# Two normalisations: the reciprocal deviation stays in PSUM and VectorE multiplies with it there, in place of GpSimd from SBUF

## The chip, the core and the metric

The kernel runs on one core of a Trainium2 chip. A core has five engines with a program each: TensorE (PE in the profile, its weight loads PEld), VectorE (DVE), ScalarE (ACT), GpSimd (POOL) and SyncE (SP), which here only issues DMAs. They are ordered by semaphores alone: an instruction waits until a counter has a value, and everything behind it on its engine waits with it. The metric is the device time of one execution in microseconds.

## The reference

Thirty-two images of 64 channels and 56 x 56 points pass through a group normalisation, a 3 x 3 convolution with the signs of its weights, attention within each image, and a layer of eight experts. Both of the later parts begin with a normalisation over the channels of each point, which is where the change is made:

```python
def _ln_t(v, eps=1e-05):
    m = jnp.mean(v, axis=-1, keepdims=True)
    s = jnp.var(v, axis=-1, keepdims=True)
    return (v - m) / jnp.sqrt(s + eps)
...
x = x + _L0_conv_ref(_gn(x), L0_conv_weight)
t = _to_tokens(x)
t = t + _L1_attn_ref(_ln_t(t), L1_attn_W_q, L1_attn_W_k, L1_attn_W_v, L1_attn_W_o, L1_attn_b_o)
t = t + _L1_ffn_ref(_ln_t(t), L1_ffn_Wr, L1_ffn_br, L1_ffn_W1, ...)
```

Attention is over 3136 points with 64 channels and 32 wide queries, keys and values; it adds its normalised input to its result. The experts' gate uses the mean over the 32 images of the second normalisation's result.

## The kernel before, in words

The kernel has two phases. The first (lines 277 to 850) does everything up to the second normalisation, image by image; the second (from line 1024 on) applies the experts. The change is in the first.

An image passes four stages: `normalize` (group statistics, and the image written as two half-precision parts into `pad`), `prepare` (convolution, first normalisation, projections to queries, keys and values), `attend` (maxima of the scores, scores, exponentials, value matmuls, output projection) and `norms` (second normalisation). The program is a pipeline of slots: in each slot one image is in each of the four stages, so four images are worked on at once. The order inside a slot is a table of numbers, `timeline` (lines 133 to 182), in which 192 places, one for each of an image's 8 x 24 score matmuls, are the scale. Each piece of work has a place on it (`PREPARE_AT`, `NORMS_AT`, ...), and all engines walk the sorted table (`walk`, line 245), ScalarE and GpSimd with a lag of 0.28 places and VectorE with 0.06 on some entries. `max_places` (line 108) spreads the 175 maxima of an image over the slot by a weight of work per piece (`WORK`) and `BALANCE`. Every engine executes its pieces strictly in that order.

Points are packed: the 128 partitions hold 64 channels of two halves of the image, and each normalisation is done in four pieces of 392 columns (`CH = 4`, `CW = 392`). For a piece q the first normalisation does this:

- TensorE multiplies `tres` with a centring matrix into the PSUM bank `xb` (`mean`, L823); ScalarE writes the square into `sq` and a copy into `xn` (L685, L686). The copy frees the bank.
- TensorE averages the squares into `xb` (`var`, L828). ScalarE takes Ln with the epsilon into `rstd` in SBUF (L692), which frees the bank, and then Exp with scale -0.5 in place in SBUF (L694): the reciprocal deviation.
- GpSimd multiplies `xn` with `rstd` (L491) and then adds `tres` into `base` (L493), which attention's result is added to later. TensorE projects `xn` to queries and keys (`proj`, L835).

The second normalisation is the same on `t2` (L801, L726, L727, L805, L732, L734, L497); behind its last piece GpSimd issues a DMA that adds `xn2` to the running sum `feat` (L501), and SyncE stores `t2` and `xn2` (L429, L430).

There is one bank `xb`. The convolution, means, variances, the group statistics, the value projection (L847) and attention's output projection with its divide (L795, L637, L640) use it in turn; the semaphore `x_used` counts the uses that ended, and TensorE waits for the count of all uses before. Three banks rotate for the maxima and the query and key projections (`m_bank`, `MB = 3`), three for the scores.

Behind the projections ScalarE writes a half-precision part into `parts` (L700) and VectorE the remainder (L615). SyncE then issues seven DMAs that spread `parts` into `qs` and `ks` (`spread`, L423 and L426), for which the image's first maximum matmul (L762) waits. Maxima of four blocks of 128 queries become a row: VectorE reduces and transposes (L578, L581), ScalarE splits it (L661, L663), GpSimd takes the remainder (L487), and SyncE issues eight small DMAs (four for the last block) into `qs` (`row`, L418), which the scores need. GpSimd's main work is to add the exponentials of three blocks (`sum`, L479, L482), for which the value matmuls wait (L778, L780).

Of the kernel before, what the change touches and what calls it, by code (L numbers as in the profile page):

```python
# [23 lines left out]
P = 128  # L24
# [8 lines left out]
CH = 4  # L33
# [44 lines left out]
SUM_LAG, APPLY_LAG, REST_LAG = 3.01, 2.05, 0.7  # L78
GATHER_AFTER, PROJECT_AFTER, DEN_AFTER, DIVIDE_AFTER, DIVIDE_STEP = 0.35, 2.81, 0.96, 2.2, 1.0
STATS_AT, STATS_STEP, PAD_AT, PAD_STEP = 75.86, 2.7, 118.84, 17.71  # L80
PREPARE_AT = (1.65, 5.68, 7.39, 10.01, 13.79, 15.48, 17.59, 27.42, 30.81, 34.37, 37.44, 41.12)
NORMS_AT = (73.7, 77.39, 80.61, 83.14, 85.52, 88.63, 98.33, 105.76)
PROJ_AT, SPREAD_AFTER = 4.69, 1.85
VALUES_AT = (47.28, 57.77)
BORDER, LAST_MAX = 56.34, 0.52
ROW_AFTER = (0.96, 1.94, 3.2, 3.46)
FETCH_AT, STORE_AT = 53.27, 142.64
# [8 lines left out]
def beside_visit(at):  # L96
# [7 lines left out]
        "var": (0.0, 0.66), "proj": (0.48, 0.5), "values": (1.8, 1.0)}  # L104
MAX_WORK, BALANCE = (0.53, 0.19), 0.6
# [27 lines left out]
def timeline(lag, ahead=AHEAD, before=AHEAD, border=BORDER):  # L133
# [19 lines left out]
    for n, (kind, q) in enumerate((("mean", 0), ("mean", 1), ("var", 0), ("mean", 2), ("var", 1), ("mean", 3), ("var", 2), ("var", 3))):  # L153
        order.append((NORMS_AT[n] + lag, "norms", kind, (q,)))
        if kind == "var":
            order.append((NORMS_AT[n] + APPLY_LAG, "norms", "apply", (q,)))
    order += [(STATS_AT + STATS_STEP * m, "normalize", "stats", (m,)) for m in range(MC)]
# [34 lines left out]
def rows_needed(c):  # L192
# [5 lines left out]
           ("attend", "project"), ("norms", "project"), ("norms", "mean"), ("norms", "var"))  # L198

# [45 lines left out]
def walk(engine, images, lag, step):  # L245
# [5 lines left out]
    def slot(order, normalize, prepare, attend, norms):  # L251
# [12 lines left out]
        for _, stage, kind, args in order:  # L264
            if stages[stage] is not None:
                x_use = x_uses.get((stage, "project", args[:1]) if kind in ("den", "divide") else (stage, kind, args))
# [10 lines left out]
def attention_phase(nc, images, x, conv_w, w_q, w_k, w_v, w_o, b_o, ident_in, block_in, pair_in, t2_dram, x2_dram, ident, feat, xin, experts):  # L277
# [5 lines left out]
    with ctx:  # L283
# [22 lines left out]
        sq, rstd = sb("sq", [P, 2, CW]), sb("rstd", [P, 2, CW])  # L306
# [22 lines left out]
        def held(c, k):  # L329
# [6 lines left out]
        sq2, rstd2 = sb("sq2", [P, 2, CW]), sb("rstd2", [P, 2, CW])  # L336
# [12 lines left out]
        x_used = sem("x_used")  # L349
        conv_done, mean_done, sq_ready, var_done, rstd_ready, xn_ready, base_ready = (  # L350
            sem(n) for n in ("conv_done", "mean_done", "sq_ready", "var_done", "rstd_ready", "xn_ready", "base_ready"))
# [917 lines left out]
```

## Time and profile before

| | |
|---|---|
| median of 3 runs | 6533.35 us (6526.57 to 6533.87) |
| the profiled execution | 6536.22 us, its span 6534.4 us |
| busy, TensorE | 6258.1 us (96%) |
| busy, GpSimd | 4787.0 us (73%) |
| busy, ScalarE | 4471.5 us (68%) |
| busy, VectorE | 4436.4 us (68%) |
| mean granted TensorE clock | 0.988 of full |

The span is the time from the first to the last instruction on the core. A busy TensorE is not one at its peak, as the ends of its matmuls are modelled and matmuls overlap; short stalls stand between the starts of its matmuls. The first phase fills about the first 5440 us of the span, the second the rest. Times in the rows below are counted from the start of the span.

### The profile page before, as it was taken

What the parts mean: (1) busy time and instruction counts of PE and PEld (TensorE: products, weight loads), DVE (VectorE), ACT (ScalarE), POOL (GpSimd) and SP (SyncE); (2) the same over time, 40 slices, a digit from 0 to 9 for tenths busy, and PEclk for the clock granted to TensorE, in tenths of its full rate; (3) what the DMA queues carried; (4) which work ended last, traced back from release to release, by engine and by line L of the source; (5) the groups of instructions that cost most, each with busy time, mean ns of one, the idle gap of its engine ahead of it and who ended that gap; (6) DMA issues with size and microseconds to landing.
All of it is one profiled execution on the core that took longest, in us unless ns stands there. A gap on an engine that the chain in (4) does not pass through costs nothing. (4 is left out here: it accounts for less than half of the span.)

```text
span 6534.4 us, 130832 instructions
## 1 busy us (share of the span) xinstructions
PE 6258.1 (96%) x50614; PEld 2411.2 (37%) x50614; DVE 4436.4 (68%) x8406; ACT 4471.5 (68%) x10256; POOL 4787.0 (73%) x3347
## 2 busy tenths in 40 slices
PE   5999999999999999999999999999999998999999
PEld 1333333333333333333333333333333333444443
DVE  5877677777777777777777777777777634666665
ACT  1677777777777777777777777777777774666665
POOL 2788888888888888888888888888888882333322
PEclk7999999999999999999999999999999998999999
DMA  2111111111111111111111111111111012444443
GB/s 40 23 38 38 38 38 38 38 38 38 38 38 38 38 36 37 37 36 38 36 38 38 38 38 38 38 38 38 38 38 38 23 33 76 105 105 107 107 104 92
DMA packets 299465, 312.53 MB, mean 48 GB/s; under 512 B 217192, under 2 KB 274928, under 8 KB 294752
## 3 DMA queue, kind: packets, MB, share of 16 engines
q1 hardware_dynamic: 281952, 252.77, 16.6%
q0 software_dynamic: 16896, 51.40, 3.9%
q8 instruction: 403, 6.60, 0.4%
q14 instruction: 214, 1.75, 0.1%
HBM read 162.23 MB, written 77.18 MB: 37 GB/s over the span
## 5 line engine op out<-in xcount | busy, mean ns | idle before, releaser
L572 DVE TENSOR_REDUCE part_max<-bank 128x1 f32<-128x448 f32 x5600 | 3177.7, 616 | 971.9 <-PE bank L762 950.4
L705 ACT ACTIVATE probs<-bank 128x392 f32<-128x392 f32 x6400 | 2755.1, 501 | 1063.8 <-PE bank L769 1053.6
L479 POOL TENSOR_TENSOR psum<-probs 128x784 f32<-128x784 f32 x1024 | 1912.9, 1868 | 274.0 <-ACT probs L705 261.5
L762 PE MATMUL bank<-ks,qs 96*128 96x448 f16 x5600 | 2008.4, 359 | 91.6 <-DMA ks<-parts 54.5
L769 PE MATMUL bank<-qs,ks 98*128 98x392 f16 x6400 | 1978.2, 332 | 69.4 <-ACT probs L705 56.6
L482 POOL TENSOR_TENSOR psum<-psum,probs 128x784 f32<-128x784 f32 x1024 | 1896.8, 1852 | 148.9 <-POOL psum L479 3.0
L778 PE MATMUL bank<-probs,vs 128*32 128x392 f32 x12288 | 1562.0, 500 | 3.4 <-POOL psum L482 3.4
L780 PE MATMUL bank<-psum,ones 128*32 128x392 f32 x4096 | 1548.4, 501 | 0.0
L762 PEld LDWEIGHTS bank<-ks,qs 96*128 96x128 f16 x5600 | 544.7, 97 | 1292.5 <-DVE part_max L572 610.3
L769 PEld LDWEIGHTS bank<-qs,ks 98*128 98x128 f16 x6400 | 615.6, 98 | 866.5 <-ACT probs L705 557.5
L1090 ACT ACTIVATE h<-l_bank,xin 128x392 f32<-128x392 f32 x1024 | 637.7, 673 | 415.4 <-PE l_bank L1184 415.4
L1139 DVE SCALAR_TENSOR_TENSOR h<-l_bank,xin,gate_w 128x784 f32<-128x784 f32 x512 | 529.3, 1034 | 413.1 <-PE l_bank L1195 413.1
L778 PEld LDWEIGHTS bank<-probs,vs 128*32 128x32 f32 x12288 | 408.0, 109 | 712.2 <-issue 692.0
L1035 POOL DMA_DIRECT2D out_dram<-fin x256 | 185.7, 730 | 527.7 <-DVE fin L1133 523.5
L1195 PE MATMUL l_bank<-h,xin 64*64 64x392 f32 x4096 | 455.8, 515 | 0.5 <-DVE h L1139 0.5
L1184 PE MATMUL l_bank<-xs,xin 64*64 64x392 f32 x4096 | 431.3, 491 | 1.4 <-ACT h L1090 0.8
L1208 PE MATMUL even_bank<-h,xin 64*64 64x392 f32 x2048 | 422.4, 489 | 0.5 <-DVE h L1139 0.5
L1208 PE MATMUL odd_bank<-h,xin 64*64 64x392 f32 x2048 | 422.4, 489 | 0.0
L780 PEld LDWEIGHTS bank<-psum,ones 128*32 128x32 f32 x4096 | 367.3, 109 | 0.0
L491 POOL TENSOR_TENSOR xn<-xn,rstd 128x392 f32<-128x392 f32 x128 | 130.4, 1018 | 300.3 <-ACT rstd L694 300.3
L1071 POOL TENSOR_TENSOR res<-res,bias_w 128x392 f32<-128x392 f32 x128 | 129.4, 1011 | 251.9 <-DMA res<-t_dram 222.7
L711 ACT ACTIVATE osb<-bank 128x392 f32<-128x392 f32 x256 | 127.1, 496 | 270.5 <-PE bank L786 270.5
(152 smaller groups left out, 5413.4 us busy)
## 6 DMA issues: line engine op xcount, KB each, us to landing
xin<-in_x_dram SPq DMA_DIRECT2D x64, 784.0 KB, 8.4
xs<-x_dram SPq DMA_DIRECT2D x512, 98.0 KB, 2.5
xpk<-in_x_dram SPq DMA_DIRECT2D x64, 392.0 KB, 12.7
feat<-xn POOLq DMA_DIRECT2D x32, 784.0 KB, 5.8
t_dram<-t SPq DMA_DIRECT2D x32, 784.0 KB, 3.4
x_dram<-xn SPq DMA_DIRECT2D x32, 784.0 KB, 4.9
res<-t_dram SPq DMA_DIRECT2D x256, 98.0 KB, 2.7
out_dram<-fin POOLq DMA_DIRECT2D x256, 98.0 KB, 2.8
```

Of the source, the lines that this page charges most:

```text
L479: gp.tensor_tensor(into, one, two, ALU.add).then_inc(sum_part, 1)
L482: gp.tensor_tensor(into, into, three, ALU.add).then_inc(sum_ready, 1)
L572: v.tensor_reduce(part_max[:, b, m:m + 1], m_bank[place.bank()][:, 0:MW], AX.X, ALU.max).then_inc(m_used, 1)
L705: s.activation(probs[:, held(c, k), :], s_bank[n % 3][:, 0:2 * QW], ACT.Exp, scale=scale).then_inc(p_ready, 1)
L762: mm(m_bank[place.bank()][:, 0:MW], qs[par][0:KS, b * P:(b + 1) * P], ks[par][0:KS, m * MW:(m + 1) * MW], start=True, stop=True).then_inc( ...
L769: mm(s_bank[(c * KB + k) % 3][:, 0:2 * QW], ks[par][0:KS + 2, k * P:(k + 1) * P], qs[par][0:KS + 2, c * 2 * QW:(c + 1) * 2 * QW], start=Tr ...
L778: mm(o_bank[n * U:(n + 1) * U, 0:2 * QW], vs[par][:, GROUP * r + n, :], probs[:, held(c, GROUP * r + n), :], start=r == 0, stop=False)
L780: mm(o_bank[GROUP * U:P, 0:2 * QW], ones[:], psum[:, (c * ROUNDS + r) % SUMS, :], start=r == 0, stop=False)
L1090: s.activation(h1[:, u.n % 2, j, :], l1_bank[(2 * u.n + j) % 3][:, 0:CW], ACT.Relu, bias=tmp["c1"][:, at:at + 1], scale=tmp["s1"][:, at:at ...
L1139: v.scalar_tensor_tensor(h2[:, u.n % 2, :, :], l2_bank[:, :, 0:CW], tmp["n2"][:, u.e:u.e + 1], gate_w[:, u.piece % 2, u.e:u.e + 1, :].broa ...
L1195: last = mm(l2_bank[to, half, 0:CW], par.w2f[rows, u.e * 2 + which, :], h1[rows, u.n % 2, side, :], start=True, stop=True)
L1208: last = mm(bank[j * C:(j + 1) * C, 0:CW], par.w3f[rows, u.e, :], h2[rows, u.n % 2, j, :], start=u.e == 0, stop=u.e == EP - 1)
```

## The change

The reciprocal deviation is no longer written to SBUF. ScalarE takes Ln in place in the PSUM bank `xb`, and Exp in place there too; the tiles `rstd` and `rstd2` are gone. VectorE, which can read PSUM, multiplies `xn` with the bank, and this product, not Ln, now counts the use of `xb` as ended (`x_used`). The projections, `base`, the store and the sum into `feat` wait for that count (`x_behind` gives its number) in place of `xn_ready` and `xn2_ready`. GpSimd keeps the addition into `base`, as a piece of its own (`base`), and the DMA into `feat` (`feat`).

With it the table of numbers is another one: places of the means, variances and convolutions shift by up to 1.2, the first value projection by one visit of the value matmuls, and the maxima are spread anew.

```diff
-SUM_LAG, APPLY_LAG, REST_LAG = 3.01, 2.05, 0.7
+BASE_LAG, FEAT_LAG = 1.02, 4.71
+SUM_LAG, APPLY_LAG, REST_LAG = 3.01, 1.07, 3.91
...
-MAX_WORK, BALANCE = (0.53, 0.19), 0.6
+        "var": (0.0, 0.66), "apply": (0.48, 0.0), "proj": (0.48, 0.5), "values": (1.8, 1.0)}
+MAX_WORK, BALANCE = (0.53, 0.19), 0.54
...
+            order.append((at + APPLY_LAG + BASE_LAG, "prepare", "base", (q,)))
...
+def x_behind(stage, kind, args):
+
+    if kind in ("den", "divide"):
+        return stage, "project", args[:1]
+    if kind in ("base", "proj"):
+        return stage, "var", args[:1]
+    if kind in ("feat", "store"):
+        return stage, "var", (CH - 1,)
+    return stage, kind, args
...
-                        sp.wait_ge(xn_ready, im.count(CH, 0))
+                        sp.wait_ge(base_ready, im.count(CH, 0))
                         fetch(sp, n)
...
-                    elif (stage, kind) == ("prepare", "apply"):
+                    elif kind == "base":
                         q, = a
-                        gp.wait_ge(rstd_ready, im.count(CH, q + 1))
-                        gp.tensor_tensor(piece(xn, q), piece(xn, q), rstd[:, q % 2, :], ALU.mult).then_inc(xn_ready, 1)
-                        gp.wait_ge(xn_ready, im.count(CH, q + 1))
+                        gp.wait_ge(x_used, place.x(place.x_use + 1))
                         gp.tensor_tensor(piece(base[:, im.parity, :], q), piece(tres, q), piece(xn, q), ALU.add).then_inc(base_ready, 1)
...
+                    elif kind == "feat":
+                        gp.wait_ge(x_used, place.x(place.x_use + 1))
+                        wait(gp, feat_ready, im.count(16, 0))
+                        gp.dma_start(feat[:, 0:HALF], xn2[:], accum_op=ALU.add).then_inc(feat_ready, 16)
...
+                    elif kind == "apply":
+                        q, = a
+                        if stage == "prepare":
+                            dve.wait_ge(rstd_ready, im.count(CH, q + 1))
+                            v.tensor_tensor(piece(xn, q), piece(xn, q), xb[:, 0:CW], ALU.mult).then_inc(x_used, 1)
+                        else:
+                            dve.wait_ge(rstd2_ready, im.count(CH, q + 1))
+                            v.tensor_tensor(piece(xn2, q), piece(xn2, q), xb[:, 0:CW], ALU.mult).then_inc(x_used, 1)
...
-                            if q >= 2:
-                                act.wait_ge(xn_ready, im.count(CH, q - 1))
                             act.wait_ge(var_done, im.count(CH, q + 1))
-                            s.activation(rstd[:, q % 2, :], xb[:, 0:CW], ACT.Ln, bias=eps5[:]).then_inc(x_used, 1)
-                            act.wait_ge(x_used, place.x(place.x_use + 1))
-                            s.activation(rstd[:, q % 2, :], rstd[:, q % 2, :], ACT.Exp, scale=-0.5).then_inc(rstd_ready, 1)
+                            s.activation(xb[:, 0:CW], xb[:, 0:CW], ACT.Ln, bias=eps5[:]).then_inc(log_ready, 1)
+                            act.wait_ge(log_ready, im.count(CH, q + 1))
+                            s.activation(xb[:, 0:CW], xb[:, 0:CW], ACT.Exp, scale=-0.5).then_inc(rstd_ready, 1)
...
                         if h == 0:
-                            pe.wait_ge(xn_ready, im.count(CH, q + 1))
+                            pe.wait_ge(x_used, place.x(place.x_use + 1))
```

Three places of a steady slot in the order of instructions follow. Lines after L80 have other numbers in the changed kernel: L762, L769 and L835 become L775, L782 and L848, L801 and L805 become L814 and L818, L795 becomes L808; L572, L578, L581 and L615 become L581, L587, L590 and L632.

TensorE in the second normalisation, before, from the first piece's variance (L805) to the third piece's mean (L801); L762 are maxima, L769 scores:

```order
L805 MATMUL bank<-sq,block 128x392
L769 MATMUL bank<-qs,ks 128x392
L762 MATMUL bank<-ks,qs 128x448
L769 MATMUL bank<-qs,ks 128x392
L762 MATMUL bank<-ks,qs 128x448
L801 MATMUL bank<-t,centre 128x392
```

And now, the variance being L818 and the mean L814:

```order
L818 MATMUL bank<-sq,block 128x392
L775 MATMUL bank<-ks,qs 128x448
L782 MATMUL bank<-qs,ks 128x392
L775 MATMUL bank<-ks,qs 128x448
L782 MATMUL bank<-qs,ks 128x392
L775 MATMUL bank<-ks,qs 128x448
L782 MATMUL bank<-qs,ks 128x392
L814 MATMUL bank<-t,centre 128x392
```

Between the two stand one maximum and one score more than before. Between the second variance and the fourth mean three maxima and three scores stand now, where three scores and two maxima stood.

VectorE ahead of the spread, before: the block's row maximum and transpose (L578, L581), the subtractions of the third and of the fourth piece's projections (L615) and maxima (L572):

```order
L578 TENSOR_REDUCE row_max<-part_max 128x4
L581 STREAM_TRANSPOSE row_turned<-row_max 128x32
L572 TENSOR_REDUCE part_max<-bank 128x1
L615 TENSOR_TENSOR parts<-bank,parts 64x2x196 x2
L572 TENSOR_REDUCE part_max<-bank 128x1 x4
L615 TENSOR_TENSOR parts<-bank,parts 64x2x196 x2
L572 TENSOR_REDUCE part_max<-bank 128x1
```

And now, with the product of the fourth piece (L595) between:

```order
L632 TENSOR_TENSOR parts<-bank,parts 64x2x196 x2
L587 TENSOR_REDUCE row_max<-part_max 128x4
L590 STREAM_TRANSPOSE row_turned<-row_max 128x32
L581 TENSOR_REDUCE part_max<-bank 128x1
L595 TENSOR_TENSOR xn<-xn,bank 128x392
L581 TENSOR_REDUCE part_max<-bank 128x1 x2
L632 TENSOR_TENSOR parts<-bank,parts 64x2x196 x2
L581 TENSOR_REDUCE part_max<-bank 128x1
```

The row maximum of the block stands behind the third piece's subtractions now, and two maxima fewer stand ahead of the fourth's.

TensorE at the fourth piece's projection (L835), before, with attention's output projection (L795):

```order
L762 MATMUL bank<-ks,qs 128x448
L769 MATMUL bank<-qs,ks 128x392 x2
L762 MATMUL bank<-ks,qs 128x448
L769 MATMUL bank<-qs,ks 128x392
L795 MATMUL bank<-osb,wo_st 32x196 x4
L795 MATMUL bank<-osb,den_st 32x196 x4
L769 MATMUL bank<-qs,ks 128x392
L835 MATMUL bank<-xn,qk_st 128x392 x2
L762 MATMUL bank<-ks,qs 128x448
```

And now:

```order
L775 MATMUL bank<-ks,qs 128x448
L782 MATMUL bank<-qs,ks 128x392 x3
L848 MATMUL bank<-xn,qk_st 128x392 x2
L808 MATMUL bank<-osb,wo_st 32x196 x4
L808 MATMUL bank<-osb,den_st 32x196 x4
L775 MATMUL bank<-ks,qs 128x448
```

The projection of the fourth piece moved ahead of the output projection, of one score and of one maximum. SyncE's order is the same up to the spread; behind it the fetch of the next image (L374, L376) stands ahead of the last block's row DMAs now, and the store of the second normalisation ahead of one block's.

## Rows read from the trace of the kernel before

**Rows 1.** Busy time in 1400 us of steady stretch: start:end, length, then busy (instructions).

```profile
3000.00:4400.00 1400.00, 1357.55 (x10137) 521.16 (x10135) 997.59 (x2013) 1017.09 (x2456) 1181.94 (x782) 1.00 0.18 39
```

**Rows 2.** Timeline, TensorE, two slot starts: start us, us, engine, line, operation, tiles, xcount.

```profile
2412.91 0.28 PE L809 MATMUL bank<-mv,pair 128*128 128x2 f32 x2
...
2577.10 0.28 PE L809 MATMUL bank<-mv,pair 128*128 128x2 f32 x2
```

**Rows 3.** Waits, 1500 to 4500 us: who, for whom: us, times, longest.

```profile
PE bank L769 <- ACT probs L705: 30.0, 73, 0.8
...
PE bank L762 <- DMA ks<-parts: 26.5, 18, 2.1
...
PEld bank L778 <- POOL psum L482: 7.7, 22, 0.5
```

**Rows 4.** Groups by line: shapes, xcount, busy us, mean ns, idle before, releaser.

```profile
L491 POOL TENSOR_TENSOR xn<-xn,rstd 128x392 f32<-128x392 f32 x128 | 130.4, 1018 | 300.3 <-ACT rstd L694 300.3
...
L610 DVE TENSOR_TENSOR tres<-bank,xpk 128x392 f32<-128x392 f32 x128 | 72.6, 567 | 193.2 <-PE bank L817 193.2
...
L732 ACT ACTIVATE rstd<-bank,eps 128x392 f32<-128x392 f32 x128 | 75.0, 586 | 19.5 <-PE bank L805 12.3
...
L734 ACT ACTIVATE rstd<-rstd 128x392 f32<-128x392 f32 x128 | 67.8, 530 | 4.0
...
L705 ACT ACTIVATE probs<-bank 128x392 f32<-128x392 f32 x6400 | 2755.1, 501 | 1063.8 <-PE bank L769 1053.6
```

**Rows 5.** Timeline, TensorE, second normalisation of that slot; idle before in brackets.

```profile
2551.48 0.82 PE L805 MATMUL bank<-sq,block 128*128 128x392 f32 x2
...
2552.14 0.33 PE L769 MATMUL bank<-qs,ks 98*128 98x392 f16 x1
...
2552.50 0.33 PE L769 MATMUL bank<-qs,ks 98*128 98x392 f16 x1
...
2552.98 0.93 PE L801 MATMUL bank<-t,centre 128*128 128x392 f32 x2
...
2556.38 0.82 PE L805 MATMUL bank<-sq,block 128*128 128x392 f32 x2
...
2557.93 0.88 PE L801 MATMUL bank<-t,centre 128*128 128x392 f32 x2
...
2558.64 0.35 PE L762 MATMUL bank<-ks,qs 96*128 96x448 f16 x1
...
2559.21 0.34 PE L769 MATMUL bank<-qs,ks 98*128 98x392 f16 x1 [0.21 <-ACT probs L705]
```

**Rows 6.** Timeline, ScalarE, Exp of the first two pieces there.

```profile
2552.96 0.53 ACT L734 ACTIVATE rstd<-rstd 128x392 f32<-128x392 f32 x1
...
2557.86 0.53 ACT L734 ACTIVATE rstd<-rstd 128x392 f32<-128x392 f32 x1
```

**Rows 7.** Timeline, SyncE's DMA issues: a row block, then the spread.

```profile
2517.61 4.88 SPq L418 DMA_DIRECT2D qs<-row_parts  x8
...
2523.30 2.93 SPq L423 DMA_DIRECT2D qs<-parts  x3
```

**Rows 8.** Timeline, TensorE, the image's first maximum.

```profile
2531.88 0.36 PE L762 MATMUL bank<-ks,qs 96*128 96x448 f16 x1 [1.71 <-DMA ks<-parts]
```

**Rows 9.** Timeline, VectorE: six maxima in a row; the third piece's subtractions.

```profile
2426.17 3.28 DVE L572 TENSOR_REDUCE part_max<-bank 128x1 f32<-128x448 f32 x6 [0.99 <-PE bank L762]
...
2515.60 1.03 DVE L615 TENSOR_TENSOR parts<-bank,parts 64x392 f16<-64x392 f32 x2 [1.64 <-ACT parts L700]
```

**Rows 10.** Timeline, GpSimd, the remainder of a row block.

```profile
2517.32 0.26 POOL L487 TENSOR_TENSOR row_parts<-row_turned,row_whole 128x32 f16<-128x32 f32 x1
```

**Rows 11.** Timeline, TensorE: behind a pad step; a variance and next mean, first normalisation.

```profile
2422.30 0.34 PE L769 MATMUL bank<-qs,ks 98*128 98x392 f16 x1 [0.76 <-ACT probs L705]
...
2484.77 0.86 PE L828 MATMUL bank<-sq,block 128*128 128x392 f32 x2
...
2488.47 0.82 PE L823 MATMUL bank<-tres,centre 128*128 128x392 f32 x2
```

More of the change, by code:

```diff
@@ L77 @@
 VISIT_AT, DOOR = 0.13, 1
-SUM_LAG, APPLY_LAG, REST_LAG = 3.01, 2.05, 0.7
[L79 to L87, printed above, removed]
+BASE_LAG, FEAT_LAG = 1.02, 4.71
+SUM_LAG, APPLY_LAG, REST_LAG = 3.01, 1.07, 3.91
+GATHER_AFTER, PROJECT_AFTER, DEN_AFTER, DIVIDE_AFTER, DIVIDE_STEP = -0.26, 2.81, 0.96, 2.2, 1.0
+STATS_AT, STATS_STEP, PAD_AT, PAD_STEP = 74.3, 3.34, 118.84, 17.83
+PREPARE_AT = (1.38, 5.4, 7.07, 9.64, 13.34, 14.99, 17.06, 26.68, 30.86, 33.88, 37.1, 40.09)
+NORMS_AT = (73.7, 77.38, 80.6, 84.03, 85.58, 88.6, 98.29, 104.58)
+PROJ_AT, SPREAD_AFTER = 4.69, 0.16
+VALUES_AT = (49.45, 57.92)
+BORDER, LAST_MAX = 56.34, -0.38
+ROW_AFTER = (0.96, 2.18, 3.2, 3.46)
+FETCH_AT, STORE_AT = 53.42, 142.64
 def visit_at(n):
@@ L156, in timeline @@
             order.append((NORMS_AT[n] + APPLY_LAG, "norms", "apply", (q,)))
+            if q == CH - 1:
+                order.append((NORMS_AT[n] + APPLY_LAG + FEAT_LAG, "norms", "feat", ()))
     order += [(STATS_AT + STATS_STEP * m, "normalize", "stats", (m,)) for m in range(MC)]
@@ L265, in slot @@
             if stages[stage] is not None:
-                x_use = x_uses.get((stage, "project", args[:1]) if kind in ("den", "divide") else (stage, kind, args))
+                x_use = x_uses.get(x_behind(stage, kind, args))
                 place = Place(m_total[0], uses.get((stage, kind, args)), after.get((stage, kind, args)), x_use, x_total[0])
@@ L305, in attention_phase @@
         tres, xn = sb("tres", [P, HALF]), sb("xn", [P, HALF])
-        sq, rstd = sb("sq", [P, 2, CW]), sb("rstd", [P, 2, CW])
+        sq = sb("sq", [P, 2, CW])
         base = sb("base", [P, 2, HALF])
@@ L335, in attention_phase @@
         xn2 = sb("xn2", [P, HALF])
[L336 removed]
+        sq2 = sb("sq2", [P, 2, CW])
         pb = [ctx.enter_context(nc.psum_tensor(f"bank{j}", [P, 512], F32)) for j in range(8)]
@@ L348, in attention_phase @@
         pad_hi, pad_lo = sem("pad_hi"), sem("pad_lo")
-        x_used = sem("x_used")
-        conv_done, mean_done, sq_ready, var_done, rstd_ready, xn_ready, base_ready = (
-            sem(n) for n in ("conv_done", "mean_done", "sq_ready", "var_done", "rstd_ready", "xn_ready", "base_ready"))
+        x_used, log_ready, log2_ready = sem("x_used"), sem("log_ready"), sem("log2_ready")
+        conv_done, mean_done, sq_ready, var_done, rstd_ready, base_ready = (
+            sem(n) for n in ("conv_done", "mean_done", "sq_ready", "var_done", "rstd_ready", "base_ready"))
         sum_part, sum_ready = sem("sum_part"), sem("sum_ready")
@@ L360, in attention_phase @@
         s_done, p_ready, o_done, o_saved, proj_done, den_ready, divided = (sem(n) for n in ("s_done", "p_ready", "o_done", "o_saved", "proj_done", "den_ready", "divided"))
-        mean2_done, sq2_ready, var2_done, rstd2_ready, xn2_ready, feat_ready = (
-            sem(n) for n in ("mean2_done", "sq2_ready", "var2_done", "rstd2_ready", "xn2_ready", "feat_ready"))
+        mean2_done, sq2_ready, var2_done, rstd2_ready, feat_ready = (
+            sem(n) for n in ("mean2_done", "sq2_ready", "var2_done", "rstd2_ready", "feat_ready"))
         t2_stored, x2_stored = [sem(f"t2_stored{j}") for j in range(2)], sem("x2_stored")
@@ L427, in step @@
                     elif kind == "store":
-                        sp.wait_ge(xn2_ready, im.count(CH, CH))
+                        sp.wait_ge(x_used, place.x(place.x_use + 1))
                         sp.dma_start(t2_dram[n].rearrange("a c n -> (a c) n"), t2[:, par, :]).then_inc(t2_stored[par], 16)
@@ L728, in step @@
                         elif kind == "var":
-                            if q >= 2:
-                                act.wait_ge(xn2_ready, im.count(CH, q - 1))
                             act.wait_ge(var2_done, im.count(CH, q + 1))
-                            s.activation(rstd2[:, q % 2, :], xb[:, 0:CW], ACT.Ln, bias=eps5[:]).then_inc(x_used, 1)
-                            act.wait_ge(x_used, place.x(place.x_use + 1))
-                            s.activation(rstd2[:, q % 2, :], rstd2[:, q % 2, :], ACT.Exp, scale=-0.5).then_inc(rstd2_ready, 1)
+                            s.activation(xb[:, 0:CW], xb[:, 0:CW], ACT.Ln, bias=eps5[:]).then_inc(log2_ready, 1)
+                            act.wait_ge(log2_ready, im.count(CH, q + 1))
+                            s.activation(xb[:, 0:CW], xb[:, 0:CW], ACT.Exp, scale=-0.5).then_inc(rstd2_ready, 1)
                 walk(act, images, ACT_LAG, step)
```

11 lines of the change are left out of this document (removed).

## The prediction

> **What bounds the kernel now.** I read four views in this order: busy time by stretch, the waits of the attention phase, the timeline of one steady slot, engine by engine, and the groups by line for durations. A slot is one turn of the pipeline over images, from one `pair` matmul (L809) to the next: 2412.91 to 2577.10, 164 us [rows 2]. In a steady stretch TensorE is busy 1358 of 1400 us while GpSimd, the next, has 1182 and VectorE 998 [rows 1]. The program order of TensorE is fixed, so a change is worth what it does to the few places where TensorE stands still. The waits name them: in 3000 us, 18 waits for the DMA into `ks`, one a slot, and 73 for ScalarE's exponentials, while GpSimd's sums cost 7.7 us in all [rows 3]. In the slot I followed, the DMA wait alone is 1.71 us [rows 8]. So taking work off GpSimd is worth nothing by itself; it is 84% busy, but next to nobody stands for it. What counts is what the longer hold of the one bank `xb` costs, and what the shorter path to the projections gives back.
>
> **The multiply itself.** Eight times per image GpSimd's product goes (1018 ns) and VectorE gets one over the same 128x392, one operand in PSUM; its nearest row is the addition L610, 567 ns [rows 4], and I take that. Bounds: 0.55, what VectorE gives a maximum in a row of six (3.28 us) [rows 9], and GpSimd's own 1.02. VectorE's load rises by 8 x 0.57 = 4.5 us per slot of 164 and stays far from full. Ln and Exp now write PSUM. No ScalarE row of before does; Ln out of PSUM takes 586, Exp between SBUF tiles 530, and the score exponential, which reads PSUM, 501 [rows 4]. I bound the pair by 1.0 us (both as the score's) and 1.2 (the old sum of 1.12 and a little), and take 1.05, nearer the score's row since both will read PSUM.
>
> The Trainium skill (ScalarE: Activation LUTs, Step-by-step: what each stage is for) says that a ScalarE result lands sooner in PSUM than in SBUF, which the rows cannot show for writes; by the 93 and 51 ns of its Perfetto Trace Analysis (Optimizing Scalar/DVE Operations) the three accesses that move give an estimate of 0.13 us per pair, and by it the sum below would fall by some 8 us.
>
> **Bank held through three engines, in the second normalisation.** Before, `xb` was free when Ln had read it. Now it is free after Exp and VectorE's product. First variance: L805 starts at 2551.48 [rows 5], Exp ends at 2552.96 + 0.53 = 2553.49, 2.0 later [rows 6]. With the product and two hand-overs of 0.05 the bank is free about 2.65 later. Until the next mean matmul TensorE now has 0.66 of its own (2551.48 to 2552.14), three maxima and three scores at 0.36 a pair (2552.14 to 2552.50) [rows 5]: 1.74. It will stand 0.9; before, the mean came at 2552.98, 1.50 behind the variance with two pairs between, of which 0.12 was a wait. Net +0.8. VectorE arrives at the product just then, with three maxima behind it that have banks of their own. Second variance: L805 at 2556.38, mean at 2557.93 with no wait, Exp ended at 2558.39 [rows 5, 6]; the order again puts three maxima and three scores between, so 1.74 against 2.65, another 0.9. But the score behind it, 0.57 behind a maximum in place of about 0.18, half a pair, waited for ScalarE [rows 5], and that wait of 0.4 goes: +0.5. Together 1.3 at the old ScalarE lengths, 1.2 at the ones I take. The third and fourth variance have no near user of `xb`; there VectorE stands in its queue for the product with maxima behind it, and three banks of maxima cover that but for about 0.1 (bounds 0 and 0.3).
>
> **The first normalisation.** The same hold is covered by other work: from variance to mean TensorE has 3.7 us (2484.77 to 2488.47) with a visit of the value matmuls between [rows 11]. I cost it at nothing; without that cover it is 1.2 each.
>
> **The path to the first maximum.** TensorE's 1.71 us wait ends when the seven DMAs that spread the projections have landed, 8.58 us after the first issue at 2523.30 [rows 7, 8]. They land one after the other, so the end moves with that first issue. It is bound by two things on SyncE's queue: VectorE's last subtraction of the projection, and the eight DMAs of a block of row maxima ahead of it, 4.88 us from 2517.61 [rows 7]. In the new order the last projection stands ahead of the attention's output projection and of one maximum, and its variance a place earlier; its data would be ready about 1.2 us sooner. The row DMAs are then the bound. Their chain begins behind VectorE's subtraction of the third projection, which now stands ahead of the row maximum: it ended at 2515.60 + 1.03 = 2516.63 [rows 9] and will end about 0.5 earlier, since ScalarE's row parts no longer come ahead of it. Five row steps of about 0.25, as GpSimd's last one [rows 10], follow, so the DMAs go out at about 2517.4 and end at 2522.3. First spread issue 1.0 earlier; I take -0.95 (bounds 0 and -1.7, the whole wait). Stalls that go between there and the first maximum, as that of the value projection, which gets a later place, are worth nothing: they only lengthen the wait for the DMA. The fetch of the next image now goes out ahead of the last row block, but behind the spread in the same queue.
>
> **The maxima elsewhere.** The new balance takes a maximum out of the work ahead of that chain (0.18, into the wait), spreads seven maxima after one visit to six, where VectorE was back to back for 3.28 us [rows 9], and puts one into the stall behind the pad step, 0.76 [rows 11]. I take -0.45 (bounds -0.8 and +0.4, since where they go instead could be as tight).
>
> **Sum.** 1.2 + 0.1 - 0.95 - 0.45 = -0.1 us a slot; about 30 slots are full, so -3 us. At the ends, where one normalisation runs alone, four holds of 1.2 less 0.45 twice for the shorter product: +4. So +1 on the profiled execution's 6536.2 us, and as the median of the three runs lies 3 below it, I forecast 6534 us: no change. The measurement of this kernel can tell about 0.2%, 13 us, which is 0.43 us a slot.
>
> **Rivals.**
> Faster: the holds do not bite, since the means in the second normalisation reach TensorE late anyway or ScalarE is quicker in place. Then -0.95 - 0.45 + 0.2 = -1.2, 36 us less: 6497. For it: the new order moves one mean later behind its variance. Against: Exp's end at 2.0 is measured, and 1.74 is counted.
> Slower: the spread does not go out earlier. Its place: SyncE's row DMAs, whose row maximum now waits behind two subtractions on VectorE and behind a ScalarE queue that must first serve the projection. If they go out at the old 2517.61 or later, the gain falls from 0.95 to 0.1, and with maxima neutral a slot costs 1.2 + 0.1 - 0.1 = +1.2: 36 us, 6570. For it: the old issue was only 0.29 behind the row remainder's start on GpSimd at 2517.32 [rows 10], so the whole gain hangs on half a microsecond of ScalarE. It decides from a gain below 0.4.
> Every normalisation pays: one bank serves all eight, and if the covers fail each pays Exp, product and hand-overs, 1.2 us: 8 x 1.2 x 32 = 307 us, 6840. Against it stand the 3.7 us of [rows 11]. The Trainium skill's rule is of this kind (Perfetto Trace Analysis, Optimizing Tensor Performance, Matmuls: independent groups should rotate through banks so that emptying one overlaps the next).
>
> **Chances.** Forecast 0.48, with its own range 6512 to 6552; faster rival 0.28, slower rival 0.21, every normalisation 0.03. Of the forecast 0.10 falls below 6520, 0.30 within 0.2%, 0.08 above 6546; with the rivals that makes 0.36 faster, 0.33 same, 0.31 slower. The range 6490 to 6574 reaches to both near rivals.
>
> **What would show it.** Right: in the timeline of a slot the second and third mean matmul of the second normalisation start about 2.65 behind their variance and wait for VectorE's product; the first spread DMA goes out about a microsecond earlier in the slot, and the first maximum still waits for `ks` for over a microsecond; GpSimd's busy time falls by some 260 us and no wait of TensorE shrinks by that. Wrong: a product on VectorE over 0.62, an in-place pair over 1.2, waits of conv or mean matmuls in the first normalisation for the product, or a first maximum that no longer waits.

## The result, and the profile after

The changed kernel takes 6712.38 us (median of four runs, 6690.51 to 6722.57) beside 6532.27 us of the kernel before on the same chip: 1.0271 times, interval 1.025 to 1.0292. It is slower by 180 us, and the forecast of no change (6490 to 6574) was wrong. A slot, from one `pair` matmul to the next, now lasts 170.65 us (median of 25 slots) in place of 163.86: 6.8 us each, and nearly all of the loss is in them.

The page of the changed kernel, its span, the busy time of the engines, and the granted clock in 40 slices:

```profile
span 6720.7 us, 130672 instructions
...
PE 6373.3 (95%) x50614; PEld 2442.6 (36%) x50614; DVE 4622.0 (69%) x8662; ACT 4462.1 (66%) x10256; POOL 4535.4 (67%) x3091
...
PEclk7999999999999999999999999999999998999999
```

GpSimd lost 252 us of work. VectorE gained 186, of which the 256 products are 144. TensorE is busy 115 us longer with the same 50614 matmuls, so some of them take longer. The mean granted clock, 0.988 before, is 0.972: the part not granted is 0.028 of 6720.7 us, 188 us, in place of 0.012 of 6534.4, 78. By this estimate some 110 us of the loss is lower clock. So two things have to be found: new waits, and what lowers the clock.

The waits of the changed kernel, 1500 to 4500 us (who, for whom: us, times, longest), to be held against [rows 3]:

```profile
PE bank L775 <- DMA ks<-parts: 44.3, 18, 3.6
PE bank L775 <- DVE part_max L581: 31.6, 17, 1.9
...
PE bank L814 <- DVE xn L598: 23.3, 34, 0.7
...
PE bank L782 <- ACT probs L720: 13.2, 35, 0.6
```

The wait for the spread has grown from 26.5 to 44.3 us, while those for ScalarE's exponentials fell from 30.0 to 13.2. The wait for VectorE's product (L598) is the one that the prediction worked out. The second line, once a slot and up to 1.9 us, was not in the prediction at all. It stands just ahead of the slot's end. VectorE there, in the slot that ends at 2330.38 (start, us, engine, line, operation, tiles, shapes, idle before):

```profile
2326.42 0.33 DVE L607 BATCH_NORM_AGGREGATE mv<-stats 128x2 f32<-128x42 f32 x1
2326.79 2.26 DVE L609 SCALAR_TENSOR_TENSOR mv<-mv 128x1 f32<-128x1 f32 x1
2328.98 2.20 DVE L581 TENSOR_REDUCE part_max<-bank 128x1 f32<-128x448 f32 x4
```

An instruction on one element per partition (L609, the last step of the next image's moments) lasts 2.26 us, and four maxima stand behind it. GpSimd in the same stretch:

```profile
2326.27 0.88 POOL L510 DMA_DIRECT2D feat<-xn  x1 [0.19 <-issue]
2326.87 2.16 POOL L494 TENSOR_TENSOR psum<-probs 128x784 f32<-128x784 f32 x1
```

The sum L494 ends at 2329.03, L609 at 2329.05. In the kernel before, the same instruction (there L592), first VectorE, then GpSimd:

```profile
2574.81 0.22 DVE L592 SCALAR_TENSOR_TENSOR mv<-mv 128x1 f32<-128x1 f32 x1
...
2573.16 1.85 POOL L482 TENSOR_TENSOR psum<-psum,probs 128x784 f32<-128x784 f32 x1
2574.97 1.02 POOL L497 TENSOR_TENSOR xn<-xn,rstd 128x392 f32<-128x392 f32 x1
```

There it came 0.2 before a sum ended and ended with it. Now it comes 0.08 before a sum begins, and ends with that one: a full sum of waiting, 2.25 to 2.27 us in every steady slot. The Trainium skill (SBUF — State Buffer, SBUF: two separate sides) has VectorE and GpSimd share one pair of ports to SBUF: a VectorE instruction with two inputs from SBUF and a GpSimd instruction that reads SBUF exclude each other for the whole length of whichever is first. The two pairs of rows agree that the instruction ends with the sum, at 0.22 and at 2.26. Which of the two counts as first they do not tell: L609's record begins 0.08 ahead of the sum's, and still it is the one that waits.

What TensorE does for it, and the granted clock around it (columns: stretch, length, PE busy, granted clock, DMA share, GB/s; the waits for the spread and for the maxima lie in the second and the fourth line, the last fence is the kernel before, behind its wait for the spread):

```profile
2329.64 0.36 PE L775 MATMUL bank<-ks,qs 96*128 96x448 f16 x1 [1.86 <-DVE part_max L581]
```
```profile
2270.00:2277.00 7.00, 6.58 (x54) 1.00 0.60 131
2277.00:2280.40 3.40, 0.78 (x6) 1.00 1.14 234
2280.40:2284.00 3.60, 3.46 (x15) 0.53 0.95 202
...
2326.00:2330.00 4.00, 2.14 (x19) 1.00 0.62 125
2330.00:2337.00 7.00, 7.00 (x51) 0.76 0.22 45
```
```profile
2531.90:2536.00 4.10, 4.04 (x34) 1.00 0.83 181
```

Behind each of the two standstills the clock falls to its lower level: 0.53 of full over 3.6 us means almost all of them at 1.2 GHz, 0.76 over 7 us about half of them. Behind the wait of 1.71 us [rows 8] in the kernel before it stayed at 1.00. So each of these waits costs its length and, at 0.47 of 3.6 us and 0.24 of 7.0 us not granted, about 1.7 us more, an estimate. Over 20 slots the 4 us behind the wait for the spread have less than the full clock in 3 slots before and in 19 now.

Last the spread. SyncE's issues in the slot that begins at 1647.55, where the first maximum waits 3.52 us:

```profile
1759.22 1.83 SPq L438 DMA_DIRECT2D qs<-parts  x3
1761.10 3.14 SPq L441 DMA_DIRECT2D ks<-parts  x4
1764.36 1.19 SPq L389 DMA_DIRECT2D xin<-in_x_dram  x2
```

The fetch follows at once; before, four row DMAs stood between. The last two spread DMAs there, a slot with a long wait, land after a median of 4.9 us, first line, against 3.6 in the slot of [rows 7], second line (KB each, us from issue to landing):

```profile
ks<-parts SPq DMA_DIRECT2D x2, 98.0 KB, 4.9
```
```profile
ks<-parts SPq DMA_DIRECT2D x2, 98.0 KB, 3.6
```

Over 20 slots the seventh landing comes 8.33 us after the first issue before (7.96 to 8.94) and 8.88 after (8.02 to 9.95), on the mean; the seventh DMA by itself takes 3.93 and 4.46 us.

### The profile page after: what moved, and what is told of

Same layout as the page of the kernel before. It is cut to its first block and busy times, and to the rows that moved or that the text cites. A ratio compares the mean times of both kernels' runs of the same rounds, so it can differ in the third digit from the quotient of the medians.

```text
span 6720.7 us, 130672 instructions
## 1 busy us (share of the span) xinstructions
PE 6373.3 (95%) x50614; PEld 2442.6 (36%) x50614; DVE 4622.0 (69%) x8662; ACT 4462.1 (66%) x10256; POOL 4535.4 (67%) x3091
## 3 DMA queue, kind: packets, MB, share of 16 engines
q14 instruction: 213, 1.74, 0.1%
## 5 line engine op out<-in xcount | busy, mean ns | idle before, releaser
L581 DVE TENSOR_REDUCE part_max<-bank 128x1 f32<-128x448 f32 x5600 | 3180.0, 614 | 873.7 <-PE bank L775 863.1
L494 POOL TENSOR_TENSOR psum<-probs 128x784 f32<-128x784 f32 x1024 | 1915.0, 1870 | 531.4 <-ACT probs L720 521.3
L775 PE MATMUL bank<-ks,qs 96*128 96x448 f16 x5600 | 2027.5, 363 | 153.7 <-DMA ks<-parts 90.2
L782 PE MATMUL bank<-qs,ks 98*128 98x392 f16 x6400 | 1970.7, 336 | 42.2 <-ACT probs L720 29.1
L791 PE MATMUL bank<-probs,vs 128*32 128x392 f32 x12288 | 1608.8, 513 | 2.1 <-POOL psum L497 2.1
L793 PE MATMUL bank<-psum,ones 128*32 128x392 f32 x4096 | 1595.2, 513 | 0.0
L775 PEld LDWEIGHTS bank<-ks,qs 96*128 96x128 f16 x5600 | 547.4, 98 | 1373.7 <-DVE part_max L581 648.9
L782 PEld LDWEIGHTS bank<-qs,ks 98*128 98x128 f16 x6400 | 622.3, 98 | 856.3 <-ACT probs L720 533.9
L506 POOL TENSOR_TENSOR base<-tres,xn 128x392 f32<-128x392 f32 x128 | 130.2, 1017 | 389.9 <-DVE xn L595 389.9
L830 PE MATMUL bank<-pad,conv_st 128*128 128x392 f16 x1536 | 290.8, 338 | 13.8 <-POOL pad L485 7.0
```

What stands on the lines that cost most here:

```text
L494: gp.tensor_tensor(into, one, two, ALU.add).then_inc(sum_part, 1)
L581: v.tensor_reduce(part_max[:, b, m:m + 1], m_bank[place.bank()][:, 0:MW], AX.X, ALU.max).then_inc(m_used, 1)
L775: mm(m_bank[place.bank()][:, 0:MW], qs[par][0:KS, b * P:(b + 1) * P], ks[par][0:KS, m * MW:(m + 1) * MW], start=True, stop=True).then_inc( ...
L782: mm(s_bank[(c * KB + k) % 3][:, 0:2 * QW], ks[par][0:KS + 2, k * P:(k + 1) * P], qs[par][0:KS + 2, c * 2 * QW:(c + 1) * 2 * QW], start=Tr ...
L791: mm(o_bank[n * U:(n + 1) * U, 0:2 * QW], vs[par][:, GROUP * r + n, :], probs[:, held(c, GROUP * r + n), :], start=r == 0, stop=False)
L793: mm(o_bank[GROUP * U:P, 0:2 * QW], ones[:], psum[:, (c * ROUNDS + r) % SUMS, :], start=r == 0, stop=False)
```

## Experiments

Every ratio is to the kernel before, timed beside the experiment.

**The fetch behind the last row block.**

```diff
-FETCH_AT, STORE_AT = 53.42, 142.64
+FETCH_AT, STORE_AT = 54.2, 142.64
```

> The changed kernel with one number put back: FETCH_AT 54.2 in place of 53.42, so that on SyncE the fetch of the next image again stands behind the last block of row maxima and not right behind the spread; the order on the other engines is the same. Theory 1 (the fetch's traffic delays the last spread DMA): the seventh spread DMA, which lands 8.0 to 9.8 us behind the first issue in the changed kernel (8.0 to 8.9 in the kernel before), lands at 8.0 to 8.6 in every slot; the first maximum's wait falls from a mean of 2.8 us to about 1.75, below what is followed by matmuls at half clock, and with those (about 1.2 us a slot) some 2.3 us a slot go: 6712 - 29 x 2.3 = 6645 us (6620 to 6670). Theory 2 (the wait is longer only because TensorE, freed of stalls before it, arrives earlier): landings and time stay, 6700 to 6725.

6693.46 us, ratio 1.0239 (1.0221 to 1.0258): 19 us less, where 67 were expected. The runs of the two kernels overlap (6690 to 6723 and 6670 to 6704), so 19 is rough; the third experiment gives 24 for the same edit. That the fetch delays the spread is right: the seventh landing is back at 8.39 us (mean of 20 slots). The size is not: the wait is 2.07 us long, not 1.75, as theory 2 has its share too. TensorE does arrive earlier than before, and in 16 of the 20 slots matmuls at the lower clock still follow.

**The moments as a tensor_scalar.** The two per-partition values are then scalars of the instruction and not tensor inputs.

```diff
-v.scalar_tensor_tensor(mv2[:, 1:2], mv2[:, 0:1], mv2[:, 0:1], mv2[:, 1:2], ALU.mult, ALU.add)
+v.tensor_scalar(mv2[:, 1:2], mv2[:, 0:1], mv2[:, 0:1], mv2[:, 1:2], ALU.mult, ALU.add)
```

> The changed kernel with VectorE's last step of the image's moments written as a tensor_scalar with two per-partition operands in place of a scalar_tensor_tensor that reads two tensors from SBUF; same place, same result. Theory 1 (that instruction, 0.22 us before and 2.26 us now, waits for GpSimd's sum to end because it reads two tensors from SBUF): it takes about 0.2 us, the maximum behind it comes on time, TensorE's wait of 1.85 us at the end of the slot goes and with it the half clock in the head of the next slot: 3.9 us a slot, 6712 - 29 x 3.9 = 6600 us (6580 to 6625). Theory 2 (whatever stands there waits, since GpSimd's DMA issue of the image feature, now a step of its own, keeps SBUF busy): 2.2 us again and 6700 to 6725.

6594.00 us, ratio 1.0089 (1.0074 to 1.0105): 118 us less. VectorE's instruction and GpSimd's sum of that kernel, in one slot:

```profile
1950.02 0.27 DVE L609 TENSOR_SCALAR mv<-mv 128x1 f32<-128x1 f32 x1
...
1950.09 2.17 POOL L494 TENSOR_TENSOR psum<-probs 128x784 f32<-128x784 f32 x1
```

Same place, same sum, same DMA issue ahead of it, and no wait: not whatever stands in this place waits, but an instruction of the other form. Theory 2 falls.

**Both.** The two edits above together.

> The fetch behind the last row block and the moments as a tensor_scalar, both in the changed kernel. If these two places and the half clock behind them are what the prediction missed, the savings add up: 6712 - 67 - 113 = 6532 us (6510 to 6560), which is the time that the prediction's own sum gave for the change. If the longer hold of the bank or VectorE's extra 4.5 us a slot costs more than the 1.2 us a slot that was worked out, it stays above 6580.

6569.71 us, ratio 1.0053 (1.004 to 1.0067): a further 24, but 35 above the kernel before, between the two outcomes expected. Two neighbouring slots show a part of it; for each the stretch of the wait and the 4 us behind it (columns as above):

```profile
1884.60:1886.70 2.10, 0.08 (x1) 1.00 0.44 72
1886.70:1890.70 4.00, 3.88 (x23) 0.68 0.78 176
2050.90:2052.60 1.70, 0.05 (x1) 1.00 0.56 76
2052.60:2056.60 4.00, 3.86 (x33) 1.00 0.82 192
```

In the first the wait was 2.08 us, 23 matmuls follow in 4 us, and the slot lasted 166.2 us. In the second it was 1.73, 33 follow, and the slot lasted 164.3. But the length of the wait alone does not decide. In two other slots of this kernel the 4 us behind a wait of 2.83 us (first line) and behind one of 1.69 us (second line) are:

```profile
1722.10:1726.10 4.00, 3.87 (x33) 1.00 0.97 226
...
2712.30:2716.30 4.00, 3.87 (x23) 0.73 0.84 198
```

The first of these slots lasted 165.3 us and the second 165.9. In the 20 slots the clock falls in 9 (in 13 with the moments alone mended, in 3 before); what else decides it stays open. What a fall costs can be read from two slots with waits of 1.74 and 1.73 us, with and without one: 166.0 and 164.3 us.

**All numbers of the order as before, with the operations of after.** The two lags that the change adds stay, and so does the weight of the new product among the maxima.

```diff
-NORMS_AT = (73.7, 77.38, 80.6, 84.03, 85.58, 88.6, 98.29, 104.58)
+NORMS_AT = (73.7, 77.39, 80.61, 83.14, 85.52, 88.63, 98.33, 105.76)
...
-FETCH_AT, STORE_AT = 53.42, 142.64
+FETCH_AT, STORE_AT = 53.27, 142.64
```

> The changed kernel's operations with all numbers of the order (places, lags, balance) as they were before; only the two lags that the change adds are kept. It separates the operations from the new order. Theory 1: the fetch part goes (67 us), the holds of the bank bite as worked out (1.3 us a slot) and the moments may or may not fall into a sum: 6560 without, 6670 with, 6620 as the middle. Theory 2 (the new order is only a help, the operations alone are what costs): above 6712. Theory 3 (the operations cost nothing, the new order is the whole loss): 6532 within 13.

6836.60 us, ratio 1.0461 (1.0447 to 1.0476): theory 2. Its waits, 1500 to 4500 us:

```profile
PE bank L814 <- DVE xn L598: 53.0, 34, 1.8
...
PE bank L808 <- DVE xn L595: 26.4, 34, 0.8
...
PE bank L836 <- DVE xn L595: 17.3, 17, 1.0
```

So the longer hold of the bank costs far more than 1.3 us a slot in the old order, in the first normalisation too (L836, L808). The new order hides most of it; it is a help, and the first three experiments found two places where the changed kernel as a whole loses. The moments meet a sum here too, 0.40 behind its start and with no DMA issue between, and again end with it:

```profile
2023.69 1.46 DVE L609 SCALAR_TENSOR_TENSOR mv<-mv 128x1 f32<-128x1 f32 x1
...
2023.29 1.85 POOL L494 TENSOR_TENSOR psum<-probs 128x784 f32<-128x784 f32 x1
```

So their length is what is left of the sum that they meet: 0.22, 1.46 and 2.26 us in three orders.

**Later first maxima**, on the kernel with both edits.

```diff
-    for first, count, start, end, stage in ((0, ahead * MR, border, SLOT - LAST_MAX, "prepare"), ...
+    for first, count, start, end, stage in ((0, ahead * MR, border + 2.0, SLOT - LAST_MAX, "prepare"), ...
```

> Starts from the kernel with the fetch and the moments mended (6570 us, 35 above the kernel before). One number more: the new image's first maxima begin 2.0 later in the order of places, so that TensorE, behind the value projection, has six scores in place of two before the first maximum that waits for the spread. There the wait has a mean of 2.07 us; slots with a wait under 2.0 last 164.2 to 164.5 us, those with 2.06 or more mostly 165 to 166.6, with matmuls at half clock behind it. Theory 1 (the rest of the loss is this wait and the half clock behind it): four scores at ScalarE's pace fill 1.5 us of the wait, it falls to about 0.5, no half clock follows, and with 0.5 us for maxima that stand closer elsewhere a slot gains 2.0 us: 6570 - 58 = 6512 us (6490 to 6535), below the kernel before. Theory 2 (the value matmuls behind it wait for GpSimd's sum at the old time anyway, or the half clock has another cause): 6555 to 6575.

6563.42 us, ratio 1.0049 (1.0036 to 1.0063): 6 less, a miss. Its waits:

```profile
PE bank L814 <- DVE xn L598: 36.3, 36, 1.3
...
PE bank L775 <- DMA ks<-parts: 7.1, 15, 0.9
```

The wait for the spread did fall to 0.48 us (mean of 20 slots). But the displaced maxima stand elsewhere: the first spread issue comes 0.7 us later in the slot, and the wait for the bank has grown by half.

**Variances and means moved in the second normalisation**, on the same kernel.

```diff
-NORMS_AT = (73.7, 77.38, 80.6, 84.03, 85.58, 88.6, 98.29, 104.58)
+NORMS_AT = (73.7, 77.38, 79.0, 84.03, 84.8, 89.5, 98.29, 104.58)
```

> Starts from the same kernel of 6570 us. In the second normalisation the first variance stands 1.6 earlier, the second 0.8 earlier and the fourth mean 0.9 later in the order of places; nothing else moves by hand. Theory 1 (the bank's hold of 2.59 us from variance to next mean is what TensorE's two waits of 0.85 and 0.71 are made of): with five pairs in place of three between the first variance and the third mean, and three and a half in place of three between the second and the fourth, the waits fall to about 0.15 and 0.45: 0.95 us a slot, 6570 - 28 = 6542 us (6530 to 6556). Theory 2 (the waits only move, to the projection behind the fourth mean or to the spread): 6562 to 6575.

6593.51 us, ratio 1.0093 (1.0077 to 1.0108): 24 more, where 28 less was expected. TensorE between a variance and the next mean:

```profile
1750.61 0.34 PE L782 MATMUL bank<-qs,ks 98*128 98x392 f16 x1 [0.30 <-ACT probs L720]
1751.33 0.36 PE L775 MATMUL bank<-ks,qs 96*128 96x448 f16 x1 [0.39 <-DVE part_max L581]
...
1751.70 0.82 PE L814 MATMUL bank<-t,centre 128*128 128x392 f32 x2
```

The mean no longer waits. But scores put in front of it wait for ScalarE, which is doing Ln and Exp, and maxima for VectorE, which is at the product. The cover was made of work that needs the same engines.

**Both of these.**

> The later first maxima and the moved variances together. If the two gains are independent: 6570 - 58 - 28 = 6484 us (6460 to 6515), faster than the kernel before by 0.7%. If they share what they save: 6512.

6521.67 us, ratio 0.9984 (0.9975 to 0.9993): 48 less than the kernel they start from, although one alone gave 6 and the other cost 24. Neither sum that was expected holds; the two places depend on each other through where the maxima go, and this was not taken apart further.

**SBUF again in the second normalisation, VectorE still multiplying**, on the kernel with both edits.

```diff
-s.activation(xb[:, 0:CW], xb[:, 0:CW], ACT.Ln, bias=eps5[:]).then_inc(log2_ready, 1)
+s.activation(rstd2[:, q % 2, :], xb[:, 0:CW], ACT.Ln, bias=eps5[:]).then_inc(x_used, 1)
...
-v.tensor_tensor(piece(xn2, q), piece(xn2, q), xb[:, 0:CW], ALU.mult).then_inc(x_used, 1)
+v.tensor_tensor(piece(xn2, q), piece(xn2, q), rstd2[:, q % 2, :], ALU.mult).then_inc(xn2_ready, 1)
```

> Starts from the same kernel of 6570 us and undoes one half of the change in the second normalisation: the reciprocal deviation goes back to SBUF, but VectorE still multiplies, now with two operands from SBUF. It separates the hold of the bank from the engine. Theory 1 (a VectorE instruction that reads two tensors from SBUF waits until GpSimd's sum has ended, as the moments did): TensorE's two waits for the bank, 1.55 us together, go, but the product lasts 1.2 to 2.4 us where it lasted 0.56, four times a slot, with maxima behind it; 6590 us (6550 to 6640). Theory 2 (only small instructions wait, the product does not): it lasts 0.5 to 0.6 and the time falls to 6525 (6515 to 6540).

6546.37 us, ratio 1.0017 (1.0008 to 1.0026): 23 less, between the two ranges expected. Two of a slot's products on VectorE, and GpSimd around them:

```profile
1756.58 0.57 DVE L598 TENSOR_TENSOR xn<-xn,rstd 128x392 f32<-128x392 f32 x1 [0.75 <-ACT rstd L749]
1760.68 1.00 DVE L598 TENSOR_TENSOR xn<-xn,rstd 128x392 f32<-128x392 f32 x1 [0.35 <-ACT rstd L749]
...
1757.39 1.86 POOL L494 TENSOR_TENSOR psum<-probs 128x784 f32<-128x784 f32 x1 [1.19 <-ACT probs L720]
1759.40 1.86 POOL L497 TENSOR_TENSOR psum<-psum,probs 128x784 f32<-128x784 f32 x1
```

The product at 1756.58 falls into a pause of GpSimd and lasts 0.57. The one at 1760.68 meets a sum that ends at 1761.26 and ends 0.42 behind it. Theory 1 is right in kind, but only one product in four meets a sum, so the bank set free is worth more than the port costs.

**SBUF and the later first maxima.**

> The later first maxima together with the second normalisation's reciprocal deviation in SBUF (VectorE multiplies). With the later maxima alone TensorE waited 1.04 and 1.30 us a slot for the bank in the second normalisation; with SBUF alone these waits went and the fourth product lasted 1.0 in place of 0.56. Theory 1 (the later maxima gained little, 6 us, because the hold then bites harder): 6563 - 29 x (2.34 - 0.4) = 6507 us (6490 to 6525). Theory 2 (SBUF is worth what it gave alone, 23 us): 6540.

6501.24 us, ratio 0.9949 (0.9936 to 0.9963): theory 1. Without the hold the later maxima gain 45 us in place of 6.

**Filling the wait with work that changes nothing**, on the kernel with both edits.

```diff
+    for _ in range(5):
+        mm(m_bank[place.bank()][:, 0:MW], conv_st[:, 0, 0, :], qs[1 - par][:, 0:MW], start=True, stop=True)
     pe.wait_ge(qk_ready, im.count(16 * PARTS, PARTS * 16))
```

The wait for a free bank of maxima goes ahead of them.

> The kernel of 6570 us (fetch and moments mended) with nothing moved, but five matmuls of 448 columns whose result is overwritten put on TensorE in front of the wait for the spread: about 0.95 us of work inside a wait of 2.07 us. Its output is the same. Theory 1 (the half clock comes from the long standstill itself): the unbroken standstill stays under 2 us in nearly all slots, no matmuls at half clock follow, a slot is 0.8 to 1.0 us shorter although TensorE does more: 6545 us (6535 to 6556). Theory 2 (the half clock has another cause, or what follows is late anyway): 6565 to 6580.

6555.22 us, ratio 1.0033 (1.002 to 1.0045): 14 less with five matmuls more per image, so theory 1, in part. The mean clock rose from 0.985 to 0.988, and the clock falls in 4 of the 20 slots in place of 9: five slots in 20 at 1.7 us, over 29 slots, are 12 us, an estimate of nearly the whole gain. TensorE in one slot:

```profile
1707.72 1.11 PE L775 MATMUL bank<-qs,conv_st 128*128 128x448 f16 x5
1710.07 0.36 PE L777 MATMUL bank<-ks,qs 96*128 96x448 f16 x1 [1.24 <-DMA ks<-parts]
```

Some slots with a remaining wait of 1.6 to 1.8 us still last 166.8 us, so the gain fell short of the 25 us expected.

**The later first maxima in the kernel before**, the same line as above.

> The kernel before with the later first maxima alone, to see whether that gain belongs to the change. There the wait for the spread has a mean of 1.49 us. Theory 1 (the place is good in both): the wait falls to about 0.2, 0.5 us is lost to closer maxima: 0.8 us a slot and the half clock of every fifth slot, 6533 - 30 = 6503 us (6490 to 6520). Theory 2 (the maxima that move crowd the second normalisation as much as is gained): 6525 to 6540.

6489.97 us, ratio 0.9932 (0.9919 to 0.9946), the fastest of all. Its waits:

```profile
PE bank L762 <- DMA ks<-parts: 3.3, 6, 0.7
```

The wait for the spread, 26.5 us in [rows 3], is 3.3. The place is good in both kernels, and with it the kernel before is 11 us ahead of the best one that multiplies on VectorE.

**A closing sum**: SBUF and the filling together.

> A closing sum: the kernel of 6570 us (fetch and moments mended) with the second normalisation's reciprocal deviation in SBUF (alone 23 us) and the five filling matmuls in front of the wait for the spread (alone 14 us). If the loss of 178 us is made of these four parts, 118 + 24 + 23 + 14, this one stands at the time of the kernel before: 6570 - 23 - 14 = 6533 us (6524 to 6543). If the two share a gain (an earlier slot part only lengthens the wait), it stays at 6545 or above.

6521.99 us, ratio 0.998 (0.9971 to 0.9989): 13 us below the kernel before, and a little below the range expected. From the changed kernel to here the steps are 118 (moments), 24 (fetch), 23 (bank) and 24 (standstill, 14 without the SBUF edit): 190 us, against a loss of 180. So these four places give back the whole loss; the last two depend on one another. That is not to say that the change costs nothing elsewhere: what the new order gains is still in this kernel, and the filling undoes no part of the change. It was not tried on the kernel before, where the clock falls in 3 of 20 slots too.

## Why the prediction was wrong

Two steps failed. The sum had no term for VectorE's moments, which cost 118 us; and it let time freed ahead of the wait for the spread be worth nothing, where it cost the lower clock.

**Durations: right.** The product was taken at 0.57 and lasts 562 ns, the pair of Ln and Exp in place at 1.05 and lasts 562 + 482 ns. That is 0.07 us less than the 586 + 530 of before, about half of the 0.13 that the prediction gave beside its sum as an estimate:

```profile
L598 DVE TENSOR_TENSOR xn<-xn,bank 128x392 f32<-128x392 f32 x128 | 71.9, 562 | 72.2 <-ACT bank L747 69.0
L745 ACT ACTIVATE bank<-bank,eps 128x392 f32<-128x392 f32 x128 | 71.9, 562 | 10.9 <-PE bank L818 7.6
...
L747 ACT ACTIVATE bank<-bank 128x392 f32<-128x392 f32 x128 | 61.7, 482 | 4.0
```

**The held bank in the second normalisation: right.** The means were to start 2.65 behind their variance and wait for the product. They start 2.59 behind (2301.77 to 2304.36, 2307.39 to 2309.98):

```profile
2301.77 0.82 PE L818 MATMUL bank<-sq,block 128*128 128x392 f32 x2
2304.36 0.93 PE L814 MATMUL bank<-t,centre 128*128 128x392 f32 x2 [0.68 <-DVE xn L598]
2307.39 0.82 PE L818 MATMUL bank<-sq,block 128*128 128x392 f32 x2
2309.98 0.93 PE L814 MATMUL bank<-t,centre 128*128 128x392 f32 x2 [0.69 <-DVE xn L598]
```

From the first variance to the value matmuls behind the last of these means, a place of the slot falls back by 1.24 us (median, from 3.65 to 4.89 late); 1.2 was the term.

**The first normalisation: mis-sized a little.** It was costed at nothing; from its first mean to its third variance the slot falls back by 0.4 us, 0.3 of it a convolution that waits for ScalarE's copy of a mean out of the bank (L703), not for a product.

**The maxima elsewhere: right where it was read.** The term of -0.45 was made of several places; at one of them, between the visits that had seven maxima and now have six, the slot gains 0.53. For the others no figure stands here.

**The path to the first maximum: the step that moves the issue held, the step behind it failed.** With the head of the slot undisturbed (both edits) the first spread DMA goes out 0.71 us earlier, at 109.67 after the slot's start in place of 110.38; -0.95 was the term. In the changed kernel itself it goes out at 111.68 (median of 20 slots), as the slot is already late there. But the prediction kept the 8.58 us to the last landing, and passed over the fetch with "behind the spread in the same queue". In the queue it is behind; its traffic still meets the last spread DMA, which lands 0.55 us later on the mean.

**"Stalls that go ... only lengthen the wait for the DMA": wrong.** That is the step that let freed time be worth nothing. The stalls that went made one wait of 2.07 us (mean of 20 slots, both edits) out of 1.49, with the fetch 2.56, and behind it the matmuls more often ran at 1.2 GHz. With both edits the score matmuls of a median slot are 1.22 us ahead of the kernel before just ahead of this wait, 0.41 ahead just behind it, and 0.17 late 8 us further on: nothing is left of the -0.95. The prediction had no term for the clock.

**The missing term.** Two thirds of the loss, 118 of 180 us, came from a place that no step spoke of. The prediction weighed VectorE by its load ("rises by 8 x 0.57 = 4.5 us per slot of 164 and stays far from full") and GpSimd by work taken away. Among what moved was GpSimd's add of the feature, which now goes out without a product ahead of it; a sum came to stand exactly where VectorE does the moments. Which of the moved pieces brought it there is not shown. The row of the moments in the trace of before, 0.22 us and ending with a sum, was a hint; it was in no row of the prediction.

**The rivals.** The faster rival fell with the holds, which do bite. The slower rival (the spread not earlier) put its price at 36 us. In the changed kernel the spread is indeed not earlier, but not for the rival's reason: with both edits it is, and the loss was five times that price. That every normalisation pays did not come about in this order; with the old numbers it did in part, as there the three waits for the product come to 53.0 + 26.4 + 17.3 us in 17 slots, 5.7 us a slot of the 9.6 that it priced. That this run's 6837 us lies so near the rival's 6840 is chance, as the moments and the clock (0.975) are in it too.

## What to carry to other kernels

When work moves between VectorE and GpSimd, list the VectorE instructions that read two tensors from SBUF, however small, and look which GpSimd instruction each will meet: here one element per partition cost 118 us, and another form of the instruction gave them back. Stalls taken away ahead of a wait with a fixed end merge into it, and the longer standstill was followed by the lower clock in more of the slots here, so fill it with work that is due anyway. Before keeping a change, try what helped it on the kernel before: here that alone gave 0.7%, more than any version with the change.

## What was not expected of the hardware

A VectorE instruction on 128x1 elements lasted 2.26 us beside a GpSimd sum of 2.16, and 0.27 as a tensor_scalar in the same place. Behind one standstill of TensorE of 2.77 us the granted clock was 0.53 for 3.6 us; in the kernel with both edits it stayed at 1.00 behind one of 2.83 and fell to 0.73 behind one of 1.69. With five idle matmuls in front of the wait the kernel became 14 us faster. A 98 KB transfer issued just ahead of a fetch of 2.4 MB landed after 4.46 us in place of 3.93, on the mean of 20 slots.
